# A fused attention and expert kernel: VectorE gets an order of its own, and the late projections pass through ScalarE and GpSimd instead of VectorE

### What does this kernel compute?

```python
# x: (4, 512, 128) float32
def attention(x, wq, w_down, wk_up, wv_up, wo):        # 16 heads of 8 dimensions
    q = (x @ wq).reshape(B, T, H, D)
    lat = x @ w_down
    k = (lat @ wk_up).reshape(B, T, H, D)
    v = (lat @ wv_up).reshape(B, T, H, D)
    q, k = _apply_rope(q, cos, sin), _apply_rope(k, cos, sin)
    scores = einsum('bqhd,bkhd->bhqk', q, k) * scale
    scores = where(page(key) <= page(query), scores, finfo.min)   # pages of 32
    attn = softmax(scores, axis=-1)
    return einsum('bhqk,bkhd->bqhd', attn, v).reshape(B, T, E) @ wo

def experts(x, gate_w, bias, w1, w2, w3):               # 8 experts, 2 per token, hidden 352
    scores = softmax(x @ gate_w.T)
    sel = top_k(scores + bias, 2)
    # each token, scaled by its score, through silu(x @ w1[e]) * (x @ w3[e]) @ w2[e]; both results added

x = x + attention(layernorm(x), ...)
x = x + experts(layernorm(x), ...)
```

### What does the change do?

The product of a late projection (batches 1 to 3) with its rope table leaves VectorE. ScalarE copies the projection from PSUM into `split_area`, which frees the bank, and GpSimd multiplies it in place with the table before it adds the two products. VectorE walks through a list of its own, `VECTOR_STEPS`: it takes the other items of a step after its first maximum, the last of them after the second, and it copies a transposed shift one step later, after that step's first maximum. In the list of the other engines the transposition of the shift moves from the front of its step to its end. The choosing of batch 2's experts moves from step 63 to step 64.

```diff
--- before.py
+++ after.py
@@ -231,7 +231,7 @@
         half_set, rstd_done, xn_ready = sem("half_set"), sem("rstd_done"), sem("xn_ready")
         w_ready = sem("w_ready")
         xT_ps, xT_copied = sem("xT_ps"), sem("xT_copied")
-        proj_done, rope_read = sem("proj_done"), sem("rope_read")
+        proj_done, rope_read, turned = sem("proj_done"), sem("rope_read"), sem("turned")
         q_step = sem("q_step")
         sum_done, part0_done, rest_done = sem("sum_done"), sem("part0_done"), sem("rest_done")
         part1_done, part2_done = sem("part1_done"), sem("part2_done")
@@ -413,7 +413,10 @@
                 if c == 0:
                     pool.wait_ge(rope_read, 2)
                 else:
-                    pool.wait_ge(bank_read, filled("project", 2 * c + 3))
+                    for i in range(2):
+                        pool.wait_ge(bank_read, filled("project", 2 * c + 2 + i))
+                        nc.gpsimd.tensor_tensor(split_area[:, i], split_area[:, i], rope[:, i], ALU.mult).then_inc(turned, 1)
+                    pool.wait_ge(turned, 2 * c)
                 if c:
                     pool.wait_ge(rest_done, c)
                     pool.wait_ge(part0_done, c)
@@ -513,6 +516,12 @@
                     act.wait_ge(bank_filled, filled("v", b - 2))
                 nc.scalar.copy(xT[:, b % 2, :], bank).then_inc(xT_copied if b == 0 else bank_read, 1)
 
+            def copy_projection(n):
+                b, i = divmod(n, 4)
+                act.wait_ge(sum_done, 2 * b - 1 + i // 2)
+                act.wait_ge(bank_filled, filled("project", n))
+                nc.scalar.copy(split_area[:, i % 2], ps_m[:]).then_inc(bank_read, 1)
+
             def round_part0(c):
                 b = chain_batch(c)
                 act.wait_ge(sum_done, c + 1)
@@ -608,6 +617,8 @@
             for what, n in STEPS + LAST_STEPS:
                 if what == "x":
                     copy_xT(n, ps_m[:])
+                elif what == "project":
+                    copy_projection(n)
                 elif what == "others":
                     load_stack(act, 0, 1, others, stack_loaded[0])
                 elif what == "round0":
@@ -684,12 +695,6 @@
                 dve.wait_ge(q_step, 4)
                 nc.vector.tensor_tensor(own[:, 2], q_area[:, 3], own[:, 1], ALU.subtract).then_inc(q_step, 1)
                 dve.wait_ge(q_step, 5)
-
-            def rotate_late(n):
-                b, i = divmod(n, 4)
-                dve.wait_ge(sum_done, 2 * b - 1 + i // 2)
-                dve.wait_ge(bank_filled, filled("project", n))
-                nc.vector.tensor_tensor(split_area[:, i % 2], ps_m[:], rope[:, i % 2], ALU.mult).then_inc(bank_read, 1)
 
             def maximum(m):
                 u, n = divmod(m, NM)
@@ -903,7 +908,7 @@
                 dve.wait_ge(down_done, n + 1)
                 nc.vector.tensor_copy(y_rows[:, n % YRING, :], ps_a[:, n % 2, HP:HP + E]).then_inc(y_ready, 1)
 
-            for what, n in STEPS + LAST_STEPS:
+            for what, n in VECTOR_STEPS + LAST_STEPS:
                 if what == "max":
                     maximum(n)
                 elif what == "split":
@@ -912,8 +917,6 @@
                     copy_shiftT(n)
                 elif what == "stats":
                     norm_stats(n)
-                elif what == "project":
-                    rotate_late(n)
                 elif what == "heads":
                     normalise_heads(n)
                 elif what == "out":
@@ -1210,7 +1213,7 @@
         at += [(rounds[0], "round0", c), (rounds[1], "round1", c), (rounds[2], "round0", c + 1), (rounds[3], "round1", c + 1)]
     chain = ("attn", "out", "norm2", "turn", "logits", "gate exp", "choose", "pick", "scale", "scale others", "ranks")
     for b, when in ((0, (27, 29, 31, 33, 35, 36, 37, 37, 38, 38, 39)), (1, (43, 45, 47, 49, 50, 51, 52, 52, 53, 53, 54)),
-                    (2, (59, 60, 61, 62, 63, 63, 64, 64, 65, 65, 65))):
+                    (2, (59, 60, 61, 62, 63, 64, 64, 64, 65, 65, 65))):
         at += [(g, what, b) for g, what in zip(when, chain)]
     at += [(41, "experts", 1), (57, "experts", 2), (68, "table", 0)]
     return at
@@ -1219,34 +1222,34 @@
 def steps():
 
 
+
     at = stages()
-    order, m = [("x", 1), ("others", 0), ("project", 4), ("project", 5)], 0
+    order = [("x", 1), ("others", 0), ("project", 4), ("project", 5)]
+    vector, shifts, m = list(order), [], 0
     for g in range(QT * (NU + 2)):
         s, kt = divmod(g, QT)
         left = MAX_PER_STEP[kt] if s < NU else 0
         v = g - 2 * QT
-
-        def maximum(more):
-            nonlocal m
-            if more:
-                order.append(("max", m))
-                m += 1
-
-        maximum(left)
-        order += [(what, n) for when, what, n in at if when == g]
+        here = [(what, n) for when, what, n in at if when == g]
+        beside = [item for item in here if item[0] != "shift"]
+        maxima = [("max", m + i) for i in range(left)]
+        m += left
+        vector += maxima[:1] + shifts + beside[:-1] + maxima[1:2] + beside[-1:] + maxima[2:]
+        if s < NU and kt == QT - 1:
+            vector.append(("split", s))
+        shifts = [item for item in here if item[0] == "shift"]
+        order += maxima[:1] + beside
         for j in range(2):
             if v >= 0:
                 order.append(("scores", 2 * v + j))
-            maximum(left > 1 + j)
+            order += maxima[1 + j:2 + j]
         if v >= 1:
             order.append(("values", v - 1))
             if v % QT == 0:
                 order.append(("gather", v // QT - 1))
-        maximum(left > 3)
-        if s < NU and kt == QT - 1:
-            order.append(("split", s))
+        order += maxima[3:] + shifts
     order += [("values", QT * NU - 1), ("gather", NU - 1)]
-    return order
+    return order, vector
 
 
 def last_steps():
@@ -1275,7 +1278,7 @@
     return order + [("turn hid", NBLK - 1), ("down", NBLK - 2), ("down", NBLK - 1)]
 
 
-STEPS, LAST_STEPS = steps(), last_steps()
+(STEPS, VECTOR_STEPS), LAST_STEPS = steps(), last_steps()
 BANK_STAGES = ("shift", "heads", "x", "project", "v", "attn", "out", "turn", "logits", "ranks")
 BANK_USE = {use: n for n, use in enumerate(
     [("wkv", 0), ("v", 0)] + [(what, n) for what, n in STEPS + LAST_STEPS if what in BANK_STAGES])}
```

### What did one profiled run look like?

How to read it: one execution, slowest core, us unless ns; L and a number is a source line. 1 busy time by engine, 2 the same in 40 slices (tenths; PEclk the granted TensorE clock), 3 DMA queues, 4 the chain that set the end, 5 groups by cost and what they waited for, 6 DMA issues and landing times.

```text
span 405.7 us, 6383 instructions
## 1 busy us (share of the span) xinstructions
PE 307.9 (76%) x1884; PEld 168.0 (41%) x1884; DVE 231.0 (57%) x708; ACT 165.6 (41%) x331; POOL 119.8 (30%) x127
## 2 busy tenths in 40 slices
PE   3647679879798797888867677577895799999920
PEld 1211323324244343443423333125663587877710
DVE  4615866886767877578777577505462233343405
ACT  1101123654355555364464356264650354544400
POOL 1434241242113500704005211601237243434420
PEclk9955557978998997599969996869988699999975
DMA  7267157111242203494001500650112122121027
GB/s 216 87 209 202 50 178 246 55 42 48 72 118 77 82 10 110 130 326 121 1 2 53 146 1 4 182 156 15 39 42 59 38 56 65 47 67 54 20 75 235
DMA packets 28644, 37.91 MB, mean 93 GB/s; under 512 B 4742, under 2 KB 25353, under 8 KB 27755
## 3 DMA queue, kind: packets, MB, share of 16 engines
q1 hardware_dynamic: 18860, 24.81, 20.7%
q10 hardware_dynamic: 7480, 8.49, 6.6%
q0 software_dynamic: 2272, 4.22, 3.2%
HBM read 25.75 MB, written 14.72 MB: 100 GB/s over the span
## 4 chain that ended last, share of the span: by engine, by line
PE 53%; DVE 22%; issue 7%; DMA 5%; another core or an unknown queue 4%; POOL 4%; ACT 3%; ACTq 0%; SPq 0%; POOLq 0%; DVEq 0%
PE ps_b L1132 11%; DVE negmax L699 8%; PE ps_a L1008 8%; PE ps_o L1047 7%; PE ps_b L1031 6%; PE ps_a L1149 5%; PE ps_m L976 4%; PE ps_a L1143 3%; DMA stack<-y_dram 2%; DMA stack<-k_dram 2%; PE ps_m L1055 2%; ACT work L540 1%; PE ps_m L981 1%; DVE shift L708 1%
## 5 line engine op out<-in xcount | busy, mean ns | idle before, releaser
L699 DVE TENSOR_REDUCE negmax<-ps_a 128x1 f32<-128x512 f32 (+3 forms) x176 | 108.4, 639 | 38.7 <-PE ps_a L1008 33.9
L540 ACT ACTIVATE work<-ps_b 128x1024 f32<-128x1024 f32 (+3 forms) x128 | 84.1, 702 | 91.7 <-PE ps_b L1031 82.5
L1008 PE MATMUL ps_a<-stack 96*128 96x512 bf16 (+3 forms) x256 | 73.0, 345 | 17.7 <-DVE negmax L699 12.9
L1031 PE MATMUL ps_b<-stack 99*128 99x512 bf16 (+3 forms) x256 | 63.1, 335 | 7.0 <-issue 3.8
L1132 PE MATMUL ps_b<-stack 128*128 x156 | 56.3, 486 | 0.6 <-issue 0.6
L486 POOL DMA_INDIRECT y_dram<-stack x39 | 38.3, 981 | 59.3 <-DVE stack L893 39.7
L899 DVE TENSOR_TENSOR stack<-ps_b,stack 128x352 f32<-128x352 f32 x39 | 20.4, 524 | 61.8 <-ACT stack L600 61.7
L1008 PEld LDWEIGHTS ps_a<-stack 96*128 96x128 bf16 x256 | 22.8, 103 | 75.1 <-DVE negmax L699 49.8
L1047 PE MATMUL ps_o<-work,v_aug 128*32 128x128 f32 (+3 forms) x512 | 53.7, 494 | 0.1
L459 POOL DMA_INDIRECT rows_dram<-rows,place x32 | 31.3, 979 | 72.6 <-DVE place L812 48.4
L1031 PEld LDWEIGHTS ps_b<-stack 99*128 99x128 bf16 x256 | 24.2, 106 | 25.7 <-issue 12.7
(11 more groups left out here) (136 smaller groups left out, 312.3 us busy)
## 6 DMA issues: line engine op xcount, KB each, us to landing
k_dram<-parts SPq DMA_DIRECT2D x9, 384.0 KB, 3.1
stack<-q_dram SPq DMA_DIRECT2D x9, 384.0 KB
stack<-k_dram SPq DMA_DIRECT2D x9, 384.0 KB
stack<-L_ffn_w ACTq DMA_DIRECT2D x2, 1408.0 KB
rows_dram<-c_pad SPq DMA_DIRECT2D x8, 322.5 KB
stack<-rows_dram SPq DMA_DIRECT2D x39, 64.5 KB
q_dram<-parts SPq DMA_DIRECT2D x12, 128.0 KB, 1.8
stack<-c_qrows SPq DMA_DIRECT2D x3, 384.0 KB
```

The costliest lines, as they stand in the source:

```text
L540: nc.scalar.activation(prob[:, v % 2, 2 * j:2 * j + 2, 0:n], ps_b2[:, j, :, 0:n], ACT.Exp, scale=SCALE).then_inc(exp_done, 1)
L699: nc.vector.tensor_reduce(to[:, a:a + nh, qt], ps_a[:, m % 2, 0:nh * P * (qt + 1)].rearrange("p (a k) -> p a k", a=nh), AXX, ALU.max, nega ...
L1008: last = nc.tensor.matmul(ps_a[:, m % 2, a * keys:(a + 1) * keys], qs(b, h, qt * P, P, SHIFT_ROW), ks(b, h, 0, keys, SHIFT_ROW), start=Tru ...
L1031: last = nc.tensor.matmul(ps_b2[:, j, a, 0:T - kt * P], ks(b, h, kt * P, P, ROWS), qs(b, h, kt * P, T - kt * P, ROWS), start=True, stop=True)
```

### How fast was the old version?

| what | value |
|---|---|
| median of three runs | 406.27 us (406.2 to 410.36) |
| profiled execution | 407.58 us, span 405.7 us |
| TensorE matmuls busy | 307.9 us (76%) |
| VectorE busy | 231.0 us (57%) |
| ScalarE busy | 165.6 us (41%) |
| GpSimd busy | 119.8 us (30%) |
| row maxima on VectorE (L699) | 176, 108.4 us |
| mean granted clock of TensorE | 0.851 of full speed |

### Did it help?

Change in run time: +3.3%.

| kernel, ten runs each | median | runs from, to | ratio to before, 95% interval |
|---|---|---|---|
| before | 406.23 us | 404.06 to 410.98 | |
| changed | 422.86 us | 416.82 to 426.66 | 1.0328 (1.0262 to 1.0394) |

The change makes the kernel 3.3% slower. The ratio is taken from the faster executions of both kernels, and the profiled one after took 423.71 us (span 421.9 us), so the stretches read from it are a little long.

A forecast was written before the change was run, and what follows sets the result against it. From 75 to 250 us no engine was taken as saturated, with TensorE and VectorE pacing each other through two buffers. From 406.3 us, 13 us of gains and a 4 us charge gave 397.3 us, range 389.5 to 404.5.

The forecast's parts named there:

- the two terms for the order: In the middle: transposing the shift at its step's end, 8 us gained; one maximum between choose and pick, 1 us gained.
- The ring of two buffers sets the pace in the middle: From 75 to 250 us no engine is saturated; TensorE and VectorE pace each other through the two buffers of ps_a.
- Transposing the shift late gives back 8 of the 14.5 us of waits for the splitting: Between 50 and 300 us, TensorE's idle time for the last splitting step shrinks: 8 of 14.5 us regained.
- A maximum between two small items keeps the ring fed, 1 us gained: On VectorE, placing one maximum between choose and pick keeps the two buffers fed: 1 us gained.
- VectorE relieved of the projections, 3 us in the middle and 1 us at the start: VectorE loses projection work and waits: 3 us gained in the paced stretch, 1 us from four projections at the start.
- 4 us charged for ScalarE and the chain on GpSimd: ScalarE's 12 copies, GpSimd's 12 products, later sums, late first chains and a possible key-load wait: 4 us lost in all.
- The strongest way to a slower end, 412 us: ScalarE waits 2.5 us for GpSimd in most of six late chains, shift regains nothing: about 412 us; slower by over 1% 0.09.

### Why was the prediction wrong?

The forecast was 397.3 us, 2% faster. It came out 3.3% slower, at a median of 422.86 us. The order of the work is the main cause: the new orders with the rope products left on VectorE took 424.99 us (4.7% slower), while the copies and products alone, in the old order, took 411.69 us (1.1% slower). The steps that failed are the two terms for the order, counted as gains of 8 and 1 us where each part costs about 2.5% by itself, and the missing term for TensorE's clock. In the trace of the changed kernel the stretch from step 12 to step 63 is 19.1 us longer for the same 1005 matmuls; 11.9 us of this are matmuls that run longer, because TensorE spends about 57 instead of 31 us at its lower clock level, and 7.2 us are more idle time of TensorE. With the new orders alone the same stretch is 15.9 us longer, 7.1 us of it busy and 8.9 us idle time.

Point by point:

- **The ring of two buffers sets the pace in the middle.** Right, but not taken far enough: with neither engine saturated, each move of a small item had to be judged by what waits behind it.
- **Transposing the shift late gives back 8 of the 14.5 us of waits for the splitting.** Wrong in sign. Those waits did go, but the late shift alone, added to the kernel before, cost 2.6% (415.09 us). TensorE's next user of the one PSUM bank stood waiting for VectorE's copy behind a maximum; with that copy ahead of the maximum and nothing else changed the kernel took 411.06 us, 4 us less, and TensorE's waits for the copy fell from 7.3 to 2.4 us. The other half came with the order of TensorE itself. Its waits for maxima rose from 9.3 to 19.2 us. Its waits for keys rose from 0.8 to 5.5 us in all. For batch 3's keys it waited 3.4 instead of 0.8 us; their load stands in its queue right behind the sending of a shift and began at 183.87 instead of 180.84 us. The earlier copy did not take this wait away (4.2 us in all for keys). The forecast had looked at when the scores need the shift (four steps on) and not at who needs the bank and the queue next.
- **A maximum between two small items keeps the ring fed, 1 us gained.** Wrong: taking the last item of a step behind the second maximum cost 9 us over the kernel with the copies alone (420.9 against 411.69 us). Nearly all of it is matmuls at the lower clock: 9.7 of the 10.6 us by which the stretch from step 12 to step 63 grows. In one place the trace shows what changes in the ring: in its old place the residual ran while TensorE computed the next scores, in the new one VectorE idles 1.90 us, then works 2.1 us on the residual while two filled buffers wait. How this brings the clock down is not shown. Moving only the items that others need soon cost 5.4 us (417.12 us), moving only the others 4.5 us (416.22 us), so it is no single dependency.
- **VectorE relieved of the projections, 3 us in the middle and 1 us at the start.** VectorE's busy time did fall by 5.2 us, but the copies alone made the kernel 4 us slower against runs on the same chip (411.69 and 407.73 us). At the start nothing much was gained: the first maximum of step 12 came at 73.4 instead of 73.6 us. In the middle GpSimd's new products hold up VectorE's small operations: the splitting of the maxima took 19.7 instead of 16.0 us in all, a single subtraction 1.19 instead of 0.18 us, and TensorE waited 3.54 instead of 1.6 us behind them. The Trainium skill, in "SBUF — State Buffer", section "Who interferes with whom", says that a VectorE instruction with two SBUF inputs contends with a GpSimd instruction that reads SBUF, and that whichever issues first gets the shared pair of ports for the whole instruction. It also names casts in a two-port mode. The trace agrees: the subtraction of two SBUF operands took 1.19 us, a cast 1.15 us, and both ended with the GpSimd instruction beside them. In which mode the cast ran the trace does not tell.
- **4 us charged for ScalarE and the chain on GpSimd.** With the gains of 3 and 1 us beside it, the forecast for the copies was no change, and they cost 4 us; that the charge has the size of the loss is luck. Part of the loss is of the forecast kind: ScalarE waited for GpSimd's sum 3.7 us in the middle of the run with the copies (0.9 us before), and TensorE 1.1 us for ScalarE's exponentials. A larger part of TensorE's 4.8 us more of idle time, 2.9 us, was waited for VectorE.
- **The strongest way to a slower end, 412 us.** It named ScalarE's waits and nothing regained from the shift. With the copies alone the kernel took 411.69 us; the end of the whole change was slower still, and the order, not ScalarE, was the main cause.
- **TensorE's clock.** No term of the sum stood for more time at the lower level. With the last item moved, TensorE was idle 36.8 against 35.9 us, yet the same matmuls took 149.0 instead of 139.3 us, at a mean granted clock of 0.85 instead of 0.91; in another kernel with the same item moved they took 155.2 us with 33.7 us of idle time. The Trainium skill, in "TensorE: Matmul & The Clock Gate", section "A second HAM failure mode: psum-queue depth-cycling", tells of short pauses between groups of matmuls, with PSUM cycling through its banks, that make the clock swing between its two levels. This case agrees as far as it can show: behind the change TensorE waits 15 times for a free buffer of the two, up to 3.0 us at a time, and spends 57 us of the stretch at the lower level against 31 us before.

What stays open: the two parts of the new order do not add. The late shift alone costs 2.6% over the kernel before, the last item alone 2.3% over the kernel with the copies; yet with the copies the kernel with the last item moved (3.4% slower than before) is as slow as the one with both (3.3%). What decides whether a given pause brings the clock down is not shown either.

### What carries over to other kernels?

Before moving a small item in a pipeline of two buffers, ask what fills each engine's wait now, and who takes the shared bank and the shared DMA queue next: a wait that goes away in one step can come back in the next when the release stands behind other work. Work moved from VectorE to GpSimd should be laid where VectorE has no small operations on SBUF that others wait for. Where the mean clock is below 1, compare the busy time of the same matmuls as well as the idle time: here a move of small items cost 10.6 us in a stretch, of which only 0.9 us were idle time of TensorE.

### What did the runs show of the hardware?

- The same pause of TensorE, 2.33 us behind the same work, left the clock at 2.4 GHz in one run and was followed by 1.2 GHz in another where it came 1.5 us later; steps 24 and 25 took 9.4 us in the first and 13.5 us in the second. One execution of each was profiled, so what decided it is not shown.
- VectorE's casts of 16 columns, with a single SBUF input, were held up by GpSimd too: 1.15 us beside a product. The next cast took 0.17 us; it began 0.02 us ahead of GpSimd's next instruction. The operations with two SBUF inputs in the same row took 1.19 and 1.12 us. Maxima that read PSUM kept their time: 641 ns in the mean with GpSimd's products, 639 ns without.
